# Where the 25 tap products of the second image are computed: all on VectorE, with six pair sums

**Profiler page.** How to read it: one execution, slowest core, us unless ns; L and a number is a source line. 1 busy time by engine, 2 the same in 40 slices (tenths; PEclk the granted TensorE clock), 3 DMA queues, 4 the chain that set the end, 5 groups by cost and what they waited for, 6 DMA issues and landing times.

```text
span 538.6 us, 4551 instructions; the slowest of 8 cores (530.8 to 538.6 us)
## 1 busy us (share of the span) xinstructions
PE 405.4 (75%) x1530; PEld 190.3 (35%) x1530; DVE 398.2 (74%) x444; ACT 220.1 (41%) x287; POOL 168.2 (31%) x104
## 2 busy tenths in 40 slices
PE   1419999788896898874888784668555797988867
PEld 1117532233592533722223221112112443435423
DVE  3775767978625415369977779979799999955995
ACT  3433889655100427456624665256542221301000
POOL 0460000000000000052524434453235667880651
PEclk9755999989556598966778866556855898999888
DMA  3760152100000003483364575473355874002400
GB/s 77 159 147 1 26 122 71 36 1 0 1 0 1 1 0 89 116 208 76 107 175 112 130 166 143 93 195 87 104 132 125 222 184 118 0 0 70 134 0 29
DMA packets 17311, 46.59 MB, mean 87 GB/s; under 512 B 4987, under 2 KB 6809, under 8 KB 17165
## 3 DMA queue, kind: packets, MB, share of 16 engines
q1 hardware_dynamic: 17289, 46.31, 35.1%
HBM read 30.51 MB, written 2.62 MB: 62 GB/s over the span
## 4 chain that ended last, share of the span: by engine, by line
PE 26%; DVE 23%; issue 7%; DMA 4%; POOL 3%; ACT 3%; SPq 1%; POOLq 0%; DVEq 0%; ACTq 0%
DVE delta_rows L1814 9%; PE spare L1505 5%; DVE late L1297 4%; PE ysum L1494 4%; DMA late<-du_scratch 3%; PE spare L1593 3%; PE ysum L1593 2%; DVE late L1349 2%; POOL late L1333 2%; PE delta_rows L1609 2%; PE ysum L1484 2%; PE spare L1533 1%; PE spare L1538 1%; DVE late L1814 1%; PE delta_rows L153 1%
## 5 line engine op out<-in xcount | busy, mean ns | idle before, releaser
L1333 POOL TENSOR_TENSOR late<-late,early 128x1024 f32<-128x1024 f32 x45 | 94.2, 2106 | 173.4 <-PE ysum L1494 76.9
L1814 DVE TENSOR_TENSOR_SCAN delta_rows<-delta_rows,late 128x1024 f32<-128x1024 f32 x42 | 96.1, 2288 | 26.4 <-POOL late L1333 15.2
L1703 ACT ACTIVATE delta_rows<-delta_rows,w_nega 128x1024 f32<-128x1024 f32 x48 | 52.2, 1087 | 105.7 <-PE delta_rows L1609 105.6
L1609 PE MATMUL delta_rows<-dstk,w_sel 96*128 96x512 f32 x96 | 48.0, 590 | 46.8 <-DVE late L1349 39.2
L1349 DVE TENSOR_TENSOR late<-delta_rows,early 128x1024 f32<-128x1024 f32 x42 | 51.3, 1221 | 1.2
L1297 POOL TENSOR_TENSOR late<-late 128x768 f32<-128x768 f32 x25 | 42.4, 1713 | 26.3 <-DVE late L1922 14.4
L1609 PEld LDWEIGHTS delta_rows<-dstk,w_sel 96*128 96x128 f32 x96 | 19.4, 238 | 80.7 <-DVE late L1349 43.4
L1494 PE MATMUL ysum<-late,w_ysel 128*32 128x512 f32 x192 | 45.6, 850 | 0.0
L1297 DVE TENSOR_TENSOR late<-late 128x768 f32<-128x768 f32 x25 | 39.9, 1617 | 0.0
L1593 PE MATMUL spare<-late,w_eye 128*128 128x384 f32 x100 | 36.9, 513 | 3.9 <-POOL late L1297 3.0
L1505 PE MATMUL spare<-early,w_wconv 96*96 96x512 f32 x64 | 34.0, 681 | 5.7 <-ACT early L1741 3.3
(11 more groups left out here) (235 smaller groups left out, 672.8 us busy)
## 6 DMA issues: line engine op xcount, KB each, us to landing
late<-du_scratch SPq DMA_DIRECT2D x48, 512.0 KB, 5.5
dstk<-early SPq DMA_DIRECT2D x16, 192.0 KB, 3.9
early<-late SPq DMA_DIRECT2D x21, 128.0 KB, 2.4
late<-late SPq DMA_DIRECT2D x4, 567.0 KB
early<-bc_scratch SPq DMA_DIRECT2D x4, 512.0 KB, 6.3
late<-late SPq DMA_DIRECT2D x4, 504.0 KB, 5.4
du_scratch<-early SPq DMA_DIRECT2D x4, 384.0 KB, 3.3
late<-late SPq DMA_DIRECT2D x2, 697.5 KB, 6.9
```

The source lines that it names most:

```text
L1333: engine.tensor_tensor(hs[q % 6][:], du[q % 3][:], bst[par][:], ALU.mult).then_inc(s_dbu[k].sem, 1)
L1609: mm = nc.tensor.matmul(pd[q % 2][:, half(h)], sel, dstk[j][:, half(h)], start=True, stop=True)
L1703: nc.scalar.activation(pd[q % 2][:], pd[q % 2][:], ACT.Exp, scale=env["nega"][:, c * NG + g:c * NG + g + 1]).then_inc(s_da.sem, 1)
L1814: nc.vector.tensor_tensor_scan(state(img, q)[:], pd[q % 2][:], hs[q % 6][:], 0.0, ALU.mult, ALU.add).then_inc(s_h.sem, 1)
```

**Timings so far.**

| | before |
|---|---|
| median of 3 runs | 541.57 us (541.08 to 541.66) |
| profiled execution: time, span of its slowest core | 540.7 us, 538.6 us |
| VectorE busy | 399.7 us (74%) |
| TensorE busy | 395.5 us (73%) |
| GpSimd busy | 169.6 us (31%) |
| tap products on VectorE, both images | 25, 43.0 us |
| tap products on GpSimd, both images | 25, 44.6 us |

**Reference program.**

```python
x = layer0_likelihood(x)        # small per-channel MLP
x = layer1_long_convolution(x)  # 55x55 kernel, by FFT
x = layer2_state_space_scan(x)  # 192 channels, 16 states, 1024 steps
# layer 3, with a normalisation ahead of it and a residual around it
n = normalise(x)
w = einsum("bchw,cf->bfhw", n, filt_w)             # f = 25 taps x 8 heads
y = sum(w[tap, head] * shifted(n, tap) for tap in range(25))
out = x + y
```

**Modification.** The second image's list in `POOL_TAPS` becomes empty, so VectorE computes all 25 of its products. Its list of pairs goes from eight to six. The first image keeps its lists.

```diff
-POOL_TAPS = [(1, 3, 5, 7, 9, 11, 13, 15, 17, 19, 20, 21, 22, 23, 24), (1, 3, 6, 8, 11, 13, 16, 18, 20, 22)]
-PAIR_TAPS = [(), (5, 7, 10, 12, 15, 17, 20, 22)]
+POOL_TAPS = [(1, 3, 5, 7, 9, 11, 13, 15, 17, 19, 20, 21, 22, 23, 24), ()]
+PAIR_TAPS = [(), (5, 8, 11, 14, 17, 20)]
```

**Predicted.** VectorE sets the pace until its last pair sum, done near 521.8 us; five TensorE tap sums then end at 528.5 to 529.7 us, 5.3 to 6.5 us sooner. Forecast 535.8 us, 5.8 us less, range 534.0 to 538.2.

**After the run.** Faster: a run takes 1.4% less time than it did.

| | before | after |
|---|---|---|
| median of 4 runs | 541.62 us (541.08 to 541.79) | 533.71 us (532.13 to 535.29) |
| profiled execution: time, span of its slowest core | 540.7, 538.6 us | 535.29, 533.5 us |
| VectorE busy | 399.7 us | 390.4 us |
| GpSimd busy | 169.6 us | 150.0 us |
| TensorE busy | 395.5 us | 403.7 us |

The kernel is 7.9 us faster: ratio 0.9856, 95% interval 0.9825 to 0.9886. The forecast was 5.8 us, with a range that began at 534.0 us, so the time lies 0.3 us outside it. VectorE does ten products more and two pair sums fewer, and is busy for 9.3 us less. The two profiled executions differ by 5.4 us only: after the change the slowest core reached the taps at 498.61 us, before it at 496.85 us.

A forecast was written before the change was run, and what follows sets the result against it.

The forecast's parts named there:

- VectorE issues 31 instructions at undisturbed rates, three taps and a pair sum in 3.69 us: Second image's taps: VectorE gets 31 instructions in place of 23, at 0.88 us a product; last pair sum done near 521.8 us.
- TensorE adds 19 times and still waits for VectorE until the last pair sum: Second image's taps: TensorE sums 19 times, not 17; two taps a cycle take 2.7 to 3.2 us, below VectorE's 3.69 us.
- Five tap sums at the end take 6.8 to 8.0 us, so the sums end 5.3 to 6.5 us sooner: Behind the last pair sum: five TensorE tap sums end at 528.5 to 529.7 us, where before they ended near 535.05 us.
- The copies and stores behind it do not change, ahead of the taps nothing changes: Before and after the second image's taps: the kernel keeps its times, no gain or loss counted.
- The way to the other side, a clock held low by short waits: TensorE in the taps: held at 1.2 GHz, about 2.6 us a tap, about 554 us in all; held unlikely, slower 0.03.

**Why the direction was right and the size too small.**

**Main cause.** VectorE was slowed by GpSimd, which computed 10 of the 25 products beside it. Each GpSimd product cost VectorE 1.27 us, more than the 0.88 us for which VectorE can compute that product itself. Taking the ten away saves 12.7 us, computing them on VectorE costs 8.8 us, and two pair sums fewer save 2.1 us: 6.0 us in all. VectorE's part of the taps, from its first product of the second image to the end of its last, went from 34.1 to 28.2 us. It is shown from both sides. With the ten products moved and all eight pair sums kept the kernel took 534.33 us against 540.85 us; with only the pair sums reduced to six it took 539.98 us. With ten GpSimd products put beside the changed kernel that no engine waits for, VectorE's part of the taps rose from 28.2 to 40.9 us and the kernel to 548.72 us, against 534.44 us without them. So waits of one engine for the other's products are not the cause.

The Trainium skill, SBUF — State Buffer, section "Who interferes with whom", says that a VectorE instruction with two inputs in SBUF and a GpSimd instruction that reads SBUF exclude each other, and that the one that starts first holds the other up for its whole length. By that rule the trace nearly agrees: a GpSimd product takes 1.50 us at its shortest and costs VectorE 1.27 us; an estimate by full exclusion would be 1.50 us. That the two engines slow each other is shown; through what they do it is not, as no run here tells one shared part from another.

**"VectorE issues 31 instructions at undisturbed rates, three taps and a pair sum in 3.69 us": right.** The cycle took 3.67 us, and a product 0.88 us with DMA at 0.91 beside it as well as with none. The last pair sum was done 24.7 us after the first product, where the forecast had 24.95 us.

**"TensorE adds 19 times and still waits for VectorE until the last pair sum": right.** TensorE waited 0.82 us in each cycle once it had caught up.

**"Five tap sums at the end take 6.8 to 8.0 us, so the sums end 5.3 to 6.5 us sooner": mis-sized for the core on which it was worked out.** This is the first term that failed. They took 6.72 us, 1.34 us a tap, and the granted clock stayed at 1.00. The forecast of 5.8 us took a rate near the middle between full clock and the 1.59 us a tap of the last stretch before, some 7.4 us for the five. So 0.7 us of the miss is this term, and 0.3 us is VectorE's slightly faster pace. The 1.59 us belonged to stretches that began at a low granted clock after TensorE had waited. Two cores of one execution of the kernel before show it. On its core 0 TensorE waited 3.68 us and then had the low grant at 516 to 520 us (0.57), early enough to catch up, and the sums ended 2.49 us behind VectorE's last product:

```profile
516.63 11.10 PE L1593 MATMUL ysum<-late,w_eye 128*128 128x384 f32 x28 [3.68 <-DVE late L1872]
...
527.77 0.56 DVE L1356 COPY late<-ysum 128x384 f32<-128x384 f32 x1 [2.49 <-PE ysum L1593]
```

```profile
516.00:520.00 4.00, 3.37 (x6) 1.86 (x7) 3.86 (x5) 0.00 (x0) 0.27 (x1) 0.57 0.00 0
520.00:524.00 4.00, 4.00 (x13) 2.21 (x12) 3.96 (x4) 0.00 (x0) 1.73 (x1) 1.00 0.00 0
```

On its core 7, the slowest, a low grant came in the last stretch, and the sums ended 4.17 us behind:

```profile
524.00:528.00 4.00, 2.49 (x4) 1.50 (x5) 3.96 (x4) 0.00 (x0) 0.65 (x1) 0.65 0.00 0
528.00:532.00 4.00, 4.00 (x13) 2.25 (x12) 2.88 (x4) 0.00 (x0) 0.00 (x0) 0.92 0.00 0
```

```profile
535.09 0.56 DVE L1356 COPY late<-ysum 128x384 f32<-128x384 f32 x1 [4.17 <-PE ysum L1593]
```

The 2.49 us are what three tap sums behind the last pair sum cost at full clock: the kernel with all products on VectorE and eight pair sums has the same 2.49 us. So the late low grant cost core 7 about 1.7 us.

From VectorE's first product to its copy of the sums that is 36.6 us on core 0 and 38.2 us on core 7, though VectorE's part is 34.1 us on both. After the change it is 31.5 us on every core. So the taps gained 6.75 us on the slowest core of the first pair of traces, above the forecast, and 5.1 us at the median of 16 cores of two executions before, below it. The forecast started from the 38.2 us, the longest of those 16; that its 5.8 us lies between the two is in part luck.

**"The copies and stores behind it do not change, ahead of the taps nothing changes": not wholly.** The time of the kernel less the span of its slowest core is 1.75 to 1.86 us in all runs without GpSimd products in the second image's taps and 2.03 to 2.16 us in all runs with them, the ones that nobody waits for included: 0.3 us that come and go with these products and lie outside the span. What they are was not tried. That is the second step that failed, a term that stood at nothing. Ahead of the taps nothing was seen to change: the slowest cores of two profiled executions each reached them at 496.85 and 496.76 us before, and at 498.61 and 497.51 us after.

**One core was taken for the slowest of eight.** The sum was subtracted from the median of the kernel as if each execution ended on a core like the profiled one. Over 34 runs before and 10 after the mean core gained 5.5 us, the slowest of eight 6.4 us, and the kernel 6.7 us. The first comparison, with four runs on either side, had 7.9 us; repeated with six runs of the changed kernel, its median was 534.44 us and the gain 6.9 us. The first result passed the forecast by 2.1 us. The taps account for 1.0 us of it on the core from which the forecast started, and the time outside the span for 0.3 us; about 1 us did not come back with more runs, and the repeated time lies inside the range. Some 0.9 us between the mean core and the slowest stays open.

**The way to the other side, a clock held low by short waits, did not happen.** The waits became shorter (0.82 us against up to 3.7 us) and the grant stayed at 1.00. A long wait and a low grant are seen together with the ten GpSimd products beside the changed kernel too: there TensorE waited 4.97 us, its grant from 516 to 520 us was 0.50, the lower level of 1.2 GHz, and two taps took 5.49 us, 2.7 us each, where the forecast put 2.6 us. The length of the wait alone does not settle it: in the kernel before, a wait of 2.56 us was followed by a grant of 0.70 at 516 to 520 us on core 7 and of 1.00 at 508 to 512 us on core 0. What makes the grant fall was not tested by a run of its own. The timeline line, and behind it the row of that stretch:

```profile
515.40 5.49 PE L1594 MATMUL ysum<-late,w_eye 128*128 128x384 f32 x8 [4.97 <-DVE late L1888]
```

```profile
516.00:520.00 4.00, 4.00 (x7) 1.97 (x6) 4.00 (x3) 0.00 (x0) 3.84 (x3) 0.50 0.00 0
```

**What to carry to other kernels.**

Before work is shared between VectorE and GpSimd, compare what a GpSimd instruction costs VectorE in the trace (the time of VectorE's stretch beside GpSimd less what its instructions take alone, for each GpSimd instruction) with what the same work costs on VectorE: here 1.27 us against 0.88 us, so sharing lost time on the engine that set the end. Read the undisturbed rate of an instruction from a stretch in which the other engine is idle, and cost the new rhythm with it, the clock included. Where eight cores end 17 us apart and more, the time is that of the slowest: take the gain of a stage from all cores of the trace, and leave room in the range for the slowest of eight.

**What the runs showed of the hardware.**

Two-input products of 128x768 float32 on VectorE and GpSimd nearly take turns: together, one of each takes 2.1 to 2.16 us, where VectorE's alone takes 0.88 us from one to the next and the shortest of GpSimd's 1.50 us. DMA at 0.91 of its engines did not slow VectorE's products (0.88 us each). GpSimd's ten products in the last stage add 0.3 us to the time outside the span of the slowest core.
